# Three PSUM banks for VectorE and five for ScalarE, a new order on every engine, and maxima rows in three transfers

## The chip, the cores and the metric

The kernel runs on one core of one Trainium2 chip. A core has TensorE (PE in the tables, with PEld for its weight loads), VectorE (DVE), ScalarE (ACT), GpSimd (POOL) and SyncE (SP). In this kernel SP computes nothing: it issues DMAs, and ACT issues some between its own instructions (SPq and ACTq in the rows). Each engine works through its own list of instructions strictly in order, and a wait for a semaphore holds up everything behind it on that engine. The time is device microseconds of one execution; less is better.

## The reference, cut to what matters

Two cross-attention layers run one after the other on eight batches of 128 tokens of 256 features.

```
q = x @ Wq + bq ; k = ctx @ Wk + bk ; v = ctx @ Wv + bv      # layer 0: 32 query heads, 8 key heads, of 8
p = softmax(q k^T / sqrt(8) + mask) ; o = (p v) @ Wo + bo
x1 = layernorm(o + x) * gamma + beta
xn = layernorm(x1) * ln1_w + ln1_b                           # layer 1: 16 heads of 16
q = xn @ q_w + q_b ; k, v = ctx @ k_w + k_b, ctx @ v_w + v_b
p = softmax(where(kmask, q k^T / 4, lowest)) ; h = x1 + (p v) @ cproj + b
out = h + gelu(layernorm(h) * ln2_w + ln2_b @ fc + b) @ proj + b      # 256 -> 1024 -> 256
```

All of it is float32.

## The kernel before

One batch of 128 tokens is one tile. Every projection is a float32 matmul. The scores are made in bfloat16 and yet exactly enough: a float32 query or key is split into three bfloat16 parts (`qk_high`, `qk_rest`, `qk_middle`, `qk_low` for layer 0; `k1_*` and `q1_*` for layer 1), the parts are written to HBM (`dq0_write`, `dk0_write`, `dk1_write`, `dq1_write`) and read back stacked on the partitions so that one product with 48 or 96 rows gives the sum of the six partial products (`q0_stack` in two halves `i`, `k0_stack`, `k1_stack`, `q1_stack`). A softmax needs the maximum of each row first, so the scores are made twice. `max0(b, k)` makes those of four heads in one PSUM bank and `top0(b, k)` takes their negated maxima on VectorE into `negm0`; after the eight of a batch `neg0(b)` turns `negm0` on PE, `split0(b)` splits it in three parts into the 96 partitions of `m0p`, and `m0_rows(b)` puts them as three further rows under the stacked queries `QS0`. `exp0(b, k)` then makes the transposed scores less their maximum, and `prob_0(b, k)` takes the exponential on ScalarE. `sums0`, `turn0`, `divide0`, `flip0`, `out0`, `residual0` and two normalisations follow. Layer 1 has the same steps with the index 1 (`max1` has four tiles a batch), then `flipy`, `up` (two halves, 16 matmuls each), `gelu` and `down` (16 matmuls).

PSUM has eight banks. A `Ring` deals them out: `VR` the banks that VectorE empties (`max0`, `max1`, `k1`, `vv`, `neg`, `turn`, `out`, `down`), `AR` those that ScalarE empties (`qk`, `exp`, `sums`, `flip`, `q1`, `up`). The n-th tile of a ring takes bank n modulo the ring's length, and PE waits in `fill` until the tile that had the bank before is read. Both rings have four banks (`NV = NA = 4`).

The order of the work is a list written out by hand for each engine: PE's `opening()` and `program()`, and a list at the end of each of the other engines' blocks. PE's program exists twice, with and without the mask's addition; a flag made from the largest absolute value of the mask (`abs_max` on VectorE, `turn_flag` on PE, `set_flag`) decides between them after the opening. `clamp_mask` on GpSimd readies the mask for the other case.

The gelu's result `hT` has one buffer. `gelu(b, 0)` writes it and so waits for the products of `down(b - 1)`, which read it.

Of the kernel before, what the change touches and what calls it, by code (L numbers as in the profile page):

```python
# [37 lines left out]
NV = 4  # L38
NA = 4
# [36 lines left out]
def build(nc, x, xT, cT, mask, kmask, eye, cols, vecs, wqk, wv, wo, wk1, wq1, wcp, wfc, wpj, out):  # L76
    with ExitStack() as ctx:
# [85 lines left out]
        hT = sb("hT", [P, FC, P])  # L163
# [86 lines left out]
        def _(pe):  # L250
# [99 lines left out]
            def exp0(b, k):  # L350
                if k == 0:
                    pe.wait_ge(S["m0_in"], 16 * (b + 1))
# [46 lines left out]
            def max1(b, k):  # L399
                if k == 0:  # L400
                    pe.wait_ge(S["q1_in"], 48 * (b + 1))
                    pe.wait_ge(S["k1_in"], 48 * (b + 1))
                    pe.wait_ge(S["k1_m"], 16 * (b + 1))
                    if b == 0:
                        pe.wait_ge(S["set_pool"], 2 + NK1)
# [62 lines left out]
            def down(b):  # L468
                pe.wait_ge(S["a_free"], AR.count("up", b, 1))
                if b == 0:  # L470
                    pe.wait_ge(S["in_wpj"], 32)
                tokens_out(fill(VR, "down", b)[:, 0:D], hT, w_pj).then_inc(S["v_full"], 1)
# [6 lines left out]
            def opening():  # L479
                qk(0); k1(0); turn_flag(); qk(1); vv(0); vv(1); k1(1)  # L480

            def program():
                max0(0, 0); max0(0, 1); max0(0, 2); max0(0, 3); max0(0, 4); max0(0, 5); max0(0, 6); k1(2); max0(0, 7); qk(2)
                neg0(0); max0(1, 0); max0(1, 1); max0(1, 2); k1(3); exp0(0, 0); exp0(0, 1); exp0(0, 2); exp0(0, 3); exp0(0, 4)
                exp0(0, 5); max0(1, 3); max0(1, 4); exp0(0, 6); max0(1, 5); exp0(0, 7); max0(1, 6); max0(1, 7); qk(3); sums0(0)
                vv(2); neg0(1); k1(4); max0(2, 0); max0(2, 1); qk(4); max0(2, 2); turn0(0); max0(2, 3); max0(2, 4); max0(2, 5)
                exp0(1, 0); exp0(1, 1); exp0(1, 2); flip0(0); max0(2, 6); max0(2, 7); exp0(1, 3); exp0(1, 4); exp0(1, 5)
                exp0(1, 6); out0(0); neg0(2); exp0(1, 7); k1(5); qk(5); sums0(1); vv(3); max0(3, 0); exp0(2, 0); exp0(2, 1)
                exp0(2, 2); exp0(2, 3); turn0(1); exp0(2, 4); max0(3, 1); max0(3, 2); flipx(0); max0(3, 3); flip0(1); exp0(2, 5)
                exp0(2, 6); max0(3, 4); max0(3, 5); max0(3, 6); exp0(2, 7); max0(3, 7); q1(0); out0(1); sums0(2); neg0(3); k1(6)  # L490
                turn0(2); qk(6); max0(4, 0); max0(4, 1); max0(4, 2); max0(4, 3); flip0(2); max0(4, 4); exp0(3, 0); exp0(3, 1)
                max0(4, 5); exp0(3, 2); exp0(3, 3); out0(2); flipx(1); exp0(3, 4); k1(7); max0(4, 6); max0(4, 7); q1(1); qk(7)
                exp0(3, 5); exp0(3, 6); exp0(3, 7); neg0(4); max1(0, 0); max1(0, 1); max1(0, 2); max1(0, 3); sums0(3)
                max0(5, 0); neg1(0); exp0(4, 0); flipx(2); max0(5, 1); max0(5, 2); turn0(3); exp0(4, 1); exp0(4, 2); exp0(4, 3)
                exp0(4, 4); max0(5, 3); q1(2); max0(5, 4); max0(5, 5); exp0(4, 5); exp0(4, 6); flip0(3); max0(5, 6); exp0(4, 7)
                max0(5, 7); max1(1, 0); exp1(0, 0); exp1(0, 1); exp1(0, 2); exp1(0, 3); max1(1, 1); max1(1, 2); max1(1, 3)
                neg0(5); out0(3); sums1(0); vv(4); turn1(0); neg1(1); max0(6, 0); max0(6, 1); sums0(4); flip1(0); max0(6, 2)
                exp0(5, 0); exp0(5, 1); exp0(5, 2); turn0(4); out1(0); exp0(5, 3); exp0(5, 4); exp1(1, 0); max1(2, 0)
                exp1(1, 1); exp1(1, 2); max1(2, 1); exp1(1, 3); exp0(5, 5); max1(2, 2); exp0(5, 6); max1(2, 3); flip0(4)
                exp0(5, 7); max0(6, 3); sums1(1); vv(5); flipx(3); neg1(2); out0(4); turn1(1); q1(3); sums0(5); max0(6, 4)  # L500
                flip1(1); max0(6, 5); max0(6, 6); exp1(2, 0); exp1(2, 1); exp1(2, 2); exp1(2, 3); out1(1); max0(6, 7); turn0(5)
                flipy(0); sums1(2); vv(6); neg0(6); max0(7, 0); up(0, 0); flip0(5); flipx(4); max0(7, 1); max0(7, 2); up(0, 1)
                max0(7, 3); max0(7, 4); max0(7, 5); turn1(2); flipy(1); max1(3, 0); q1(4); max1(3, 1); max1(3, 2); exp0(6, 0)
                max1(3, 3); flip1(2); exp0(6, 1); exp0(6, 2); max0(7, 6); max0(7, 7); out0(5); neg1(3); exp0(6, 3); exp0(6, 4)
                out1(2); neg0(7); exp0(6, 5); exp0(6, 6); exp0(6, 7); down(0); sums0(6); exp1(3, 0); exp1(3, 1); exp1(3, 2)
                exp1(3, 3); turn0(6); exp0(7, 0); exp0(7, 1); exp0(7, 2); exp0(7, 3); max1(4, 0); max1(4, 1); flipx(5)
# [357 lines left out]
        def _(act):  # L864
# [63 lines left out]
            def m0_rows(b):  # L928
                put_maxima0(act, b)
# [271 lines left out]
```

## Time and the profile before

| what | value |
|---|---|
| time, median of 3 runs | 247.24 us (245.21 to 250.07) |
| the profiled execution: time | 244.02 us |
| the profiled execution: span of its instructions | 242.2 us |
| the profiled execution: mean granted TensorE clock | 0.955 of full speed |

The span runs from the first to the last instruction; 1.8 us of the profiled execution's time lie outside of it. All times in the rows below are microseconds from the start of the span, of this one execution. "PE busy" counts the union of the matmuls' spans.

### The profile page before, as it was taken

The page shows a single profiled execution, that of the slowest core. Times are in us where ns is not written, and L with a number is a line of the kernel's source. Part 1 is how long each engine was busy: PE and PEld are TensorE (multiplying, and loading weights), DVE is VectorE, ACT ScalarE, POOL GpSimd, SP SyncE. Part 2 cuts the span into 40 slices and gives each one's busy share as a digit, 9 for nine tenths or more (in the row PEclk, how much of TensorE's full clock was granted, in tenths as well). Part 3 has the DMA queues.
Part 4 walks back from the last instruction along what each step waited for, and adds up shares of the span by engine and source line. Part 5 has one row for each costly group of instructions (what it writes and reads, how often), then busy time and mean ns, then how long its engine had stood idle before and what let it go on. Part 6 is the DMA issues. An engine that isn't in the chain of part 4 may idle for free.

```text
span 242.2 us, 5278 instructions
## 1 busy us (share of the span) xinstructions
PE 208.8 (86%) x1825; PEld 166.9 (69%) x1825; DVE 147.4 (61%) x383; ACT 136.7 (56%) x323; POOL 76.3 (31%) x112
## 2 busy tenths in 40 slices
PE   8397069969698969969989999999999999989874
PEld 8386055746467837727769875678998898878773
DVE  6749135767489999977778896656833363033000
ACT  2332218556476859427567866886378848842330
POOL 1887243435256571332061043043522010022000
PEclk9779959999799999988999999999999999999998
DMA  6657997968737856551415016021130400000000
GB/s 194 206 133 191 270 194 190 250 162 203 202 86 172 205 136 148 152 145 40 112 54 121 1 34 156 3 45 58 37 88 24 97 26 2 24 0 23 3 24 24
DMA packets 34612, 25.66 MB, mean 106 GB/s; under 512 B 24984, under 2 KB 30488, under 8 KB 34584
## 3 DMA queue, kind: packets, MB, share of 16 engines
q1 hardware_dynamic: 31392, 19.71, 33.9%
q10 hardware_dynamic: 3192, 5.59, 8.2%
q8 instruction: 17, 0.28, 0.5%
q14 instruction: 11, 0.09, 0.1%
HBM read 18.82 MB, written 6.16 MB: 103 GB/s over the span
## 4 chain that ended last, share of the span: by engine, by line
PE 57%; DMA 16%; DVE 7%; ACT 6%; SPq 5%; issue 3%; POOL 3%; ACTq 1%; DVEq 0%
PE VB L272 19%; PE AB L464 11%; DMA QS<-m0p 6%; PE AB L354 4%; PE AB L368 4%; DMA maskq<-in_mask 3%; PE AB L434 3%; PE VB L338 3%; DMA QS<-m1p 3%; PE AB L424 3%; DMA QS<-dq 3%; PE AB L277 2%; PE AB L261 2%; ACT prob L981 2%; PE VB L266 2%
## 5 line engine op out<-in xcount | busy, mean ns | idle before, releaser
L701 DVE TENSOR_REDUCE negm<-VB 128x4 f32<-128x512 f32 x64 | 40.7, 682 | 11.9 <-PE VB L338 11.7
L981 ACT ACTIVATE prob<-AB 128x512 f32<-128x512 f32 x64 | 34.9, 618 | 17.7 <-PE AB L354 17.7
L464 PE MATMUL AB<-yT,w_fc 128*128 128x128 f32 x256 | 31.5, 277 | 0.1
L338 PE MATMUL VB<-KS,QS 96*128 96x128 bf16 x256 | 22.1, 227 | 10.7 <-DMA QS<-dq 9.3
L272 PE MATMUL VB<-w_pj,hT 128*128 128x256 f32 x128 | 29.3, 382 | 2.2 <-ACT hT L1019 2.2
L464 PEld LDWEIGHTS AB<-yT,w_fc 128*128 128x128 f32 x256 | 29.9, 192 | 1.2 <-ACT yT L944 0.5
L338 PEld LDWEIGHTS VB<-KS,QS 96*128 96x128 bf16 x256 | 17.8, 102 | 16.9 <-DMA QS<-dq 10.6
L1019 ACT ACTIVATE hT<-AB,col 128x128 f32<-128x128 f32 x64 | 18.3, 368 | 18.8 <-PE AB L464 18.7
L272 PEld LDWEIGHTS VB<-w_pj,hT 128*128 128x128 f32 x128 | 23.8, 190 | 5.7 <-ACT hT L1019 2.7
L354 PE MATMUL AB<-QS,KS 99*128 99x512 bf16 x64 | 21.4, 405 | 6.8 <-DMA QS<-m0p 6.1
L708 DVE TENSOR_REDUCE negm<-VB 128x4 f32<-128x512 f32 x32 | 20.4, 683 | 2.8 <-PE VB L409 2.6
L835 DVE TENSOR_TENSOR res<-VB,res 128x256 f32<-128x256 f32 x8 | 3.4, 424 | 30.5 <-PE VB L272 30.5
L987 ACT ACTIVATE prob<-AB 128x512 f32<-128x512 f32 x32 | 17.2, 608 | 6.1 <-PE AB L424 6.0
L1136 POOL TENSOR_TENSOR res<-h,vec 128x256 f32<-128x256 f32 x8 | 5.8, 729 | 40.0 <-DVE h L817 39.9
L1087 POOL TENSOR_TENSOR rs<-ve,half 128x1 f32<-128x1 f32 x24 | 13.8, 576 | 13.8 <-DVE ve L667 13.5
L1124 POOL TENSOR_TENSOR q1r<-q,q1p 128x256 f32<-128x256 f32 x8 | 5.4, 674 | 39.7 <-ACT q1p L971 39.6
L368 PE MATMUL AB<-prob,V 128*32 128x512 f32 x128 | 15.4, 598 | 0.9 <-ACT prob L981 0.9
L354 PEld LDWEIGHTS AB<-QS,KS 99*128 99x128 bf16 x64 | 6.1, 101 | 12.6 <-DMA QS<-m0p 6.8
L277 PE MATMUL VB<-cTs,w_k 128*128 128x128 f32 x64 | 10.5, 317 | 3.7 <-DMA w_k<-in_wk 3.7
L277 PEld LDWEIGHTS VB<-cTs,w_k 128*128 128x128 f32 x64 | 9.7, 226 | 4.5 <-issue 3.8
L993 ACT ACTIVATE ot<-AB 128x512 f32<-128x512 f32 x8 | 4.8, 597 | 12.6 <-PE AB L368 12.5
L1083 POOL TENSOR_TENSOR res<-res,vec 128x256 f32<-128x256 f32 x8 | 5.8, 729 | 18.1 <-DMA res<-in_x 12.9
(107 smaller groups left out, 411.1 us busy)
## 6 DMA issues: line engine op xcount, KB each, us to landing
dk<-k1p SPq DMA_DIRECT2D x8, 192.0 KB, 3.2
KS<-dk SPq DMA_DIRECT2D x8, 192.0 KB, 3.0
dq<-q1p SPq DMA_DIRECT2D x8, 192.0 KB, 2.4
QS<-dq SPq DMA_DIRECT2D x8, 192.0 KB, 3.0
dq<-qkp SPq DMA_DIRECT2D x14, 96.0 KB, 3.2
QS<-dq SPq DMA_DIRECT2D x20, 64.0 KB, 2.9
QS<-dq SPq DMA_DIRECT2D x12, 96.0 KB
xTs<-in_xT SPq DMA_DIRECT2D x8, 128.0 KB, 3.5
```

The costliest lines, as they stand in the source:

```text
L272: last = mm(dst, lhs[:, c], w[:, c], start=c == 0, stop=c == chunks - 1, skip_group_check=True)
L277: last = mm(dst, w[:, c, m * P:(m + 1) * P], rhs[:, c], start=m == 0 and c == 0, stop=c == C - 1, skip_group_check=True)
L338: last = mm(bank[:, j * P:(j + 1) * P], QS0[b % 2][0:M0, k * G0 + j], KS0[b % 2][0:M0, k], start=j == 0, stop=not masked, skip_group_check ...
L354: last = mm(bank[:], KS0[b % 2][0:M0E, k], QS0[b % 2][0:M0E, k * G0:(k + 1) * G0], start=True, stop=not masked, skip_group_check=True)
L368: last = mm(bank[j * W:(j + 1) * W, :], V0[b % 2][:, kv], prob0[kv][:].rearrange("p h t -> p (h t)"), start=c == 0, stop=c == 1, skip_grou ...
L464: last = mm(bank[:, m * P:(m + 1) * P], w_fc[:, c, r * P:(r + 1) * P], yT[:, c], start=m == 0 and c == 0, stop=c == C - 1, skip_group_chec ...
L701: v.tensor_reduce(negm0[:, k * TH:(k + 1) * TH], VR.bank("max0", b, k)[:].rearrange("p (g k) -> p g k", g=TH), AX.X, ALU.max, negate=True) ...
L708: v.tensor_reduce(negm1[:, k * TH:(k + 1) * TH], VR.bank("max1", b, k)[:].rearrange("p (g k) -> p g k", g=TH), AX.X, ALU.max, negate=True) ...
L981: a(prob0[k][:].rearrange("p h t -> p (h t)"), AR.bank("exp0", b, k)[:], ACT.Exp).then_inc(S["a_free"], 1)
L987: a(prob1[k][:].rearrange("p h t -> p (h t)"), AR.bank("exp1", b, k)[:], ACT.Exp).then_inc(S["a_free"], 1)
L1019: last = a(hT[:, r], AR.bank("up", b, h)[:, m * P:(m + 1) * P], ACT.Gelu_apprx_tanh, bias=col[:, COL["fc"] + r:COL["fc"] + r + 1])
L1087: g.tensor_tensor(rs[:], ve[:], half[:, 0:1], ALU.pow).then_inc(S[done], 1)
```

## The change

It does the following.

1. `NV` is 3 and `NA` is 5: three banks for VectorE's tiles, five for ScalarE's.
2. `m0_rows(b)` is three transfers of 32 partitions of `m0p` each to one row of `QS0`, each behind its own part of `split0`, in place of one transfer of all 96 partitions behind the last part. `m1_rows(b)`, which had three transfers, waits for each part too.
3. `hT` has two buffers; `gelu(b, 0)` waits for `down(b - 2)`.
4. The mask is the last of the loads that SP issues at the start (it was the fourth of seven), and the identity the last of ACT's (it was the third).
5. Every DMA may now stand in SP's or ACT's list. At the start the write of the first batch's queries moves from SP to ACT, behind `qk_out(1)` and `k1_high(0)`, the second batch's from ACT to SP; the load `vectors` (640 KB) moves to SP, ahead of the third batch's `q0_stack`.
6. The lists are new on all engines; the functions in them are the same, but that `qk_rest(0)` and `qk_low(0)` run on VectorE. `k1_stack(0)` comes after `q0_stack(3, 1)`. One `vv` moves from the opening to the program, and `turn_flag` to the opening's end.
7. `max1` waits for `set_pool` step by step, and `k1_stack` waits for the last transfer of the batch before it.

```diff
-NV = 4
-NA = 4
+NV = 3
+NA = 5
-        hT = sb("hT", [P, FC, P])
+        hT = [sb(f"hT{i}", [P, FC, P]) for i in range(2)]
         def put_maxima0(eng, b):
-            eng.wait_ge(S["m0_split"], 3 * (b + 1))
-            eng.dma_start(QS0[b % 2][M0:M0E], m0p[:]).then_inc(S["m0_in"], 16)
+            for j in range(3):
+                eng.wait_ge(S["m0_split"], 3 * b + j + 1)
+                eng.dma_start(QS0[b % 2][M0 + j:M0 + j + 1], m0p[j * H0:(j + 1) * H0]).then_inc(S["m0_in"], 16)
             def opening():
-                qk(0); k1(0); turn_flag(); qk(1); vv(0); vv(1); k1(1)
+                qk(0); k1(0); qk(1); vv(0); k1(1); turn_flag()
             def program():
-                max0(0, 0); ... max0(0, 6); k1(2); max0(0, 7); qk(2)
-                neg0(0); max0(1, 0); max0(1, 1); max0(1, 2); k1(3); exp0(0, 0); ...
-                ... neg0(2); exp0(1, 7); k1(5); qk(5); sums0(1); vv(3); max0(3, 0); exp0(2, 0); ...
-                flipy(5); turn1(6); exp1(7, 0); exp1(7, 1); exp1(7, 2); down(4); exp1(7, 3); flip1(6); up(5, 0); sums1(7)
-                out1(6); up(5, 1); turn1(7); flip1(7); down(5); flipy(6); out1(7); up(6, 0); up(6, 1); flipy(7); down(6)
-                up(7, 0); up(7, 1); down(7)
+                qk(2); max0(0, 0); ... max0(0, 7); qk(3)
+                neg0(0); k1(2); max0(1, 0); max0(1, 1); max0(1, 2); k1(3); max0(1, 3); max0(1, 4); exp0(0, 0); ...
+                ... neg0(2); k1(4); vv(2); sums0(1); turn0(1); exp0(2, 0); ...
+                down(4); flip1(6); flipy(5); sums1(7); out1(6); turn1(7); up(5, 0); flip1(7); flipy(6); up(5, 1); out1(7)
+                up(6, 0); up(6, 1); flipy(7); down(5); up(7, 0); up(7, 1); down(6); down(7)
         @block.sync
             sp.dma_start(xTs[:, 1], xT[1]).then_inc(S["in_xc1"], 16)
-            sp.dma_start(maskq[:], mask.rearrange("b q k -> q b k")).then_inc(S["in_mask"], 16)
             sp.dma_start(cTs[:, 1], cT[1]).then_inc(S["in_xc1"], 16)
             sp.dma_start(w_v[:], wv).then_inc(S["in_wv"], 16)
             sp.dma_start(vec[:, 0:VB], vecs[0:VB].partition_broadcast(P)).then_inc(S["in_vb"], 16)
+            sp.dma_start(maskq[:], mask.rearrange("b q k -> q b k")).then_inc(S["in_mask"], 16)
-            dq0_write(0); dk0_write(0); load_bias(); k0_stack(0); dk1_write(0); tokens(2); rows_in(0); k1_stack(0); dk0_write(1)
+            dk0_write(0); tokens(2); q0_stack(0, 0); dq0_write(1); tokens(3); k0_stack(1); q0_stack(1, 0); q0_stack(1, 1)
+            tokens(4); m0_rows(0); rows_in(0); dq0_write(2); vectors(); q0_stack(2, 0); k0_stack(2); dk1_write(2); m0_rows(1)
         @block.scalar
-                if h == 0 and b >= 1:
-                    act.wait_ge(S["v_full"], VR.count("down", b - 1))
+                if h == 0 and b >= 2:
+                    act.wait_ge(S["v_full"], VR.count("down", b - 2))
-            qk_out(0); qk_high(0); qk_middle(0); k1_high(0); k1_middle(0); qk_out(1); q0_stack(0, 0); qk_high(1); q0_stack(0, 1)
+            qk_out(0); qk_high(0); qk_middle(0); qk_out(1); k1_high(0); dq0_write(0); qk_high(1); k1_middle(0); k0_stack(0)
```

## Rows read from the trace of the kernel before

**Rows 1.** The page, part 1: busy time, share of the span, instructions.

```profile
PE 208.8 (86%) x1825; PEld 166.9 (69%) x1825; DVE 147.4 (61%) x383; ACT 136.7 (56%) x323; POOL 76.3 (31%) x112
```

**Rows 2.** Windows: stretch, length, busy time by engine, TensorE clock, DMA share, GB/s.

```profile
0.00:20.00 20.00, 14.71 (x81) 13.26 (x81) 13.32 (x35) 6.08 (x14) 13.33 (x21) 0.83 0.67 186
20.00:36.00 16.00, 7.22 (x58) 6.50 (x59) 7.27 (x16) 3.47 (x10) 7.04 (x10) 0.79 0.94 213
36.00:50.00 14.00, 12.69 (x110) 8.47 (x107) 9.56 (x22) 8.64 (x21) 6.17 (x8) 1.00 0.91 218
50.00:70.00 20.00, 16.77 (x121) 11.79 (x122) 13.36 (x34) 13.14 (x31) 6.33 (x9) 0.91 0.64 159
70.00:100.00 30.00, 26.57 (x262) 19.40 (x264) 28.45 (x67) 22.02 (x55) 15.38 (x23) 1.00 0.66 160
100.00:130.00 30.00, 26.76 (x282) 18.59 (x272) 23.11 (x70) 16.25 (x33) 9.45 (x15) 0.94 0.40 100
130.00:200.00 70.00, 69.04 (x643) 58.16 (x643) 44.78 (x121) 48.69 (x114) 15.45 (x24) 1.00 0.23 56
200.00:242.00 42.00, 35.00 (x286) 30.71 (x285) 7.56 (x23) 18.40 (x49) 3.10 (x5) 0.98 0.05 15
```

**Rows 3.** Waits of PE: total us, times, longest.

```profile
PE VB L338 <- DMA QS<-dq: 9.3, 2, 7.8
PE AB L354 <- DMA QS<-m0p: 6.1, 4, 2.2
...
PE AB L424 <- DMA QS<-m1p: 1.5, 2, 1.0
...
PE VB L338 <- DVE negm L701: 0.6, 2, 0.4
```

**Rows 4.** Timeline of the opening: start, duration, instruction, idle before it.

```profile
10.17 2.05 PE L277 MATMUL VB<-cTs,w_k 128*128 128x128 f32 x8 [3.67 <-DMA w_k<-in_wk]
...
10.55 1.22 DVE L652 TENSOR_REDUCE absm<-maskq 128x1 f32<-128x1024 f32 x1 [0.75 <-DMA maskq<-in_mask]
...
11.12 0.92 SPq L203 DMA_DIRECT2D dq<-qkp  x2
...
15.54 0.37 ACT L903 ACTIVATE qk<-AB,col 128x128 f32<-128x128 f32 x1
...
15.88 2.77 POOL L1076 TENSOR_SCALAR maskq<-maskq 128x1024 f32<-128x1024 f32 x1
...
18.29 1.14 PE L338 MATMUL VB<-KS,QS 96*128 96x128 bf16 x16
...
21.34 0.95 ACTq L203 DMA_DIRECT2D dq<-qkp  x2
...
32.50 1.46 PE L338 MATMUL VB<-KS,QS 96*128 96x128 bf16 x12 [7.79 <-DMA QS<-dq]
...
50.75 0.82 PE L354 MATMUL AB<-QS,KS 99*128 99x512 bf16 x3 [1.45 <-DMA QS<-m0p]
```

**Rows 5.** Chain that ended last: maxima rows in flight, one transfer, then three.

```profile
56.65 6.08 DMA QS<-m0p
...
104.48 3.22 DMA QS<-m0p
...
120.72 3.32 DMA QS<-m1p
...
202.82 1.71 DMA QS<-m1p
```

**Rows 6.** Timeline of the tail: PE's last two `down`.

```profile
226.40 3.72 PE L272 MATMUL VB<-w_pj,hT 128*128 128x256 f32 x16 [1.01 <-ACT hT L1019]
...
234.93 3.72 PE L272 MATMUL VB<-w_pj,hT 128*128 128x256 f32 x16 [1.23 <-ACT hT L1019]
```

**Rows 7.** VectorE's maxima of a tile, by form; one `sums0` in PE's timeline.

```profile
L701 DVE TENSOR_REDUCE negm<-VB 128x4 f32<-128x512 f32 x64 | 40.7, 682 | 11.9 <-PE VB L338 11.7
...
87.13 1.93 PE L368 MATMUL AB<-prob,V 128*32 128x512 f32 x16 [0.94 <-ACT prob L981]
```

More of the change, by code:

```diff
@@ new lines, in write_queries1, with stack_keys1 @@
+        def write_queries1(eng, b):
+            eng.wait_ge(S["q1_lo"], b + 1)
+            eng.dma_start(dq1[b].rearrange("j (c d) h t -> (d h) (j c) t", c=C),
+                         q1p[:].rearrange("p j (c t) -> p (j c) t", c=C)).then_inc(S["dq1_w"], 16)
+        def stack_keys1(eng, b):
+            if b >= NK1:
+                eng.wait_ge(S["a_full"], AR.count("exp1", b - NK1, T1 - 1))
+            else:
+                eng.wait_ge(S["set_pool"], 3 + b)
+            eng.wait_ge(S["set_kbd"], 16)
+            eng.wait_ge(S["dk1_w"], 16 * (b + 1))
+            stack_keys(eng, b, dk1[b], KS1[b % NK1], D1, "k1_in")
+            if b >= 1:
+                eng.wait_ge(S["k1_m"], 16 * b)
+            eng.dma_start(KS1[b % NK1][R1:M1], dkb[b].unsqueeze(0).unsqueeze(0).broadcast_to([1, H1, P])).then_inc(S["k1_m"], 16)
@@ new lines, in stack_queries1, with put_maxima1 @@
+        def stack_queries1(eng, b):
+            if b >= 2:
+                eng.wait_ge(S["a_full"], AR.count("exp1", b - 2, T1 - 1))
+            else:
+                eng.wait_ge(S["set_pool"], b + 1)
+            eng.wait_ge(S["dq1_w"], 16 * (b + 1))
+            stack_queries(eng, b, dq1[b], QS1[b % 2], D1, "q1_in")
+        def put_maxima1(eng, b):
+            for j in range(3):
+                eng.wait_ge(S["m1_split"], 3 * b + j + 1)
+                eng.dma_start(QS1[b % 2][M1 + j:M1 + j + 1], m1p[:, j]).then_inc(S["m1_in"], 16)
@@ L486, in program @@
[L486 to L506, printed above, removed]
@@ L929, in m0_rows, with dk1_write, dq1_write, k1_stack @@
                 put_maxima0(act, b)
+            def dk1_write(b):
+                write_keys1(act, b)
+            def dq1_write(b):
+                write_queries1(act, b)
+            def k1_stack(b):
+                stack_keys1(act, b)
+            def q1_stack(b):
+                stack_queries1(act, b)
+            def m1_rows(b):
+                put_maxima1(act, b)
+            def tokens(b):
+                fetch_tokens(act, b)
+            def rows_in(b):
+                fetch_rows(act, b)
+            def vectors():
+                load_vectors(act)
+            def out0_weights():
+                load_out0(act)
+            def query1_weights():
+                load_query1(act)
+            def out1_weights():
+                load_out1(act)
+            def up_weights(c):
+                load_up(act, c)
+            def down_weights(a_):
+                load_down(act, a_)
             def k1_high(b):
@@ L1052, in _ @@
-            gelu(7, 1)
+            qk_out(0); qk_high(0); qk_middle(0); qk_out(1); k1_high(0); dq0_write(0); qk_high(1); k1_middle(0); k0_stack(0)
+            dk1_write(0); qk_middle(1); q0_stack(0, 1); dk0_write(1); qk_out(2); k1_high(1); out0_weights(); k1_middle(1)
+            dk1_write(1); qk_high(2); qk_middle(2); qk_out(3); qk_high(3); k1_high(2); dk0_write(2); k1_middle(2); prob_0(0, 0)
+            prob_0(0, 1); prob_0(0, 2); prob_0(0, 3); prob_0(0, 4); prob_0(0, 5); prob_0(0, 6); qk_middle(3); prob_0(0, 7)
@@ L1054, in _ @@
+            gelu(5, 0); at1_turned(7); y_turned(6); gelu(5, 1); gelu(6, 0); gelu(6, 1); y_turned(7); gelu(7, 0); gelu(7, 1)
         @block.gpsimd
```

297 lines of the change are left out of this document (158 added, 139 removed).

## The prediction

> **What bounds the kernel now.** I read the busy totals first, then the same totals by stretch, then PE's waits, then the timeline of the places they name. PE is busy 208.8 us, far ahead of VectorE's 147.4 and ScalarE's 136.7 [rows 1]. The change takes no matmul away, so a gain can only come out of the time in which PE stands still or runs at less than full clock. The stretches show where that is [rows 2]: 5.3 us idle in the first 20, 8.8 in the next 16, both at a granted clock near 0.8, then 11.2 between 36 and 130, only 1.0 in the 70 us up to 200, and 7.0 after that. From 130 to 200 PE is the bound and an order has nothing to win. Between 70 and 100 VectorE is busy 28.45 of 30 us, PE 26.57: there a second engine is nearly as full. In the opening the DMA engines are: share 0.94 from 20 to 36, 0.91 up to 50. PE's waits put names to the idle time [rows 3]: 9.3 us for the stacked queries, 6.1 for the maxima rows of layer 0 in four waits, 1.5 for those of layer 1. For a bank that VectorE hadn't freed it waited 0.6 us in two waits. So the banks, the headline of the change, are no bound today; the queries' round trip, the maxima rows and the tail are.
>
> **The opening.** Before, the write of the first batch's queries is issued at 11.12 and the first maxima start at 18.29, 7.17 us later [rows 4]. The second batch's write is issued at 21.34, after GpSimd has spent 2.77 us on the mask, and its maxima start at 32.50, 11.16 later, of which PE stands 7.79 [rows 4].
>
> In the new order the first write stands in ACT's list behind `qk_out(1)` and `k1_high(0)`. `qk_out(1)` needs `qk(1)`, which stands on PE behind `k1(0)`, and that waits for its weights. Before, `qk_out(1)` ended at 15.91, 5.74 us after `k1(0)` began [rows 4]; one copy more, at the row's 0.37, puts the write 6.1 us behind the start of `k1(0)`. That start comes earlier, since the weights no longer queue behind the identity (64 KB), nor beside the mask (512 KB): at 186 GB/s [rows 2] 0.35 to 3.2 us earlier; I take 2, nearer the upper end because the mask's load is what lands beside the weights (the reduction that waits for it starts at 10.55, `k1(0)` at 10.17 [rows 4]). Write at 14.3, first maxima at 21.5: 3.2 us later than before (2.0 to 4.8).
>
> The mask itself lands later, by the 608 KB now ahead of it, 3.3 us; with the reduction's 1.22 us [rows 4] and the flag that is done before 20, under cover of the first round trip. Were the write early, the flag would be what is late next.
>
> The second batch's write follows on SP right behind the first stack's issue, and no longer behind the mask's clamp on GpSimd: about 19, between the first write and the first maxima. The way from there is 7.17 us as in the first batch or 11.16 as in the second, so the maxima can start at 26 to 30. VectorE needs 8 x 0.682 = 5.5 us for the first batch's tiles [rows 7], up to 27.0, and one turn and one split of maxima follow. PE is thus ready near 28 and stands 0 to 2 us where it stood 7.79. I take 1.1, so 6.7 won. What speaks for the shorter way: `k1_stack(0)`, the 640 KB of vectors and other loads are put off, out of the stretch with the DMA share of 0.94. Sum of the opening: 3.2 - 6.7 = -3.5 us; the ends are 2.0 - 7.8 = -5.8 and, if nothing of the second wait goes, +4.8.
>
> **The maxima rows.** One transfer took 3.22 to 6.08 us from its issue [rows 5]. For layer 1, which already has three, the last landed 1.71 to 3.32 after its issue was over [rows 5]. An issue is some 0.47 us (two in 0.95 [rows 4]), so the last of three takes 2.2 to 3.8: one to two microseconds less than the single one, and the first two go while the split still runs. Against it: sixteen more issues on a queue, 7.5 us in all, behind which stacks and writes wait; and the new order has less work of PE as cover in places (ahead of `exp0(2, 0)` stand `k1(4)`, `vv(2)`, `sums0(1)` and a turn, where two projections, `sums0`, `vv` and a maxima tile stood). Bounds -6.1 (all four waits go) and +7.5. I take -2.0, a third of the waits: they are what the rows show, while SP's issues fall mostly in time in which PE has other work.
>
> By the Trainium skill (DMA: Bandwidth & Descriptors, Anatomy of one DMA) a transfer has a fixed part of about 2 us, which speaks against cutting one of 24 KB in three; by that rule, if each paid it in turn, the eight batches would lose up to 4 us apiece. The trace disagrees as far as layer 1's rows show: three in flight together end 1.71 us after the last issue. The same page (Why a DMA increments its semaphore by 16 and not by 1) says that the number of DMA engines is the largest up to 16 that divides the slowest dimension of both sides: 3 for the old transfer, 16 for each new one. No run here shows that count; it would put the term nearer -6.1.
>
> **The gelu's two buffers and the tail.** PE's last two `down` waited 1.01 and 1.23 us for the gelu's result [rows 6]. In the new order `down(5)` stands between `up(6)` and `up(7)`, and `down(6)` between `up(7)` and `down(7)`. A `down` is 3.72 us of PE work [rows 6], time enough for the gelu of the layer before it, which the single buffer forbade. Both waits go: -2.2 us. The end that stays is the last `down`, its sum and its store, as before. The bounds are -3.6 (7.0 us idle after 200 less the 3.4 after the last product ends, at about 238.6) and 0, if ScalarE comes late.
>
> **Banks, queues and the rest.** Three banks for VectorE: 0 within the forecast, since bank waits are 0.6 us today [rows 3]; what covers it is the other work of PE between VectorE's tiles, and the price without that cover is a rival below. Five banks for ScalarE gain at most what it holds PE up today, which is less than any row of PE's waits named here, so 0. Thirteen more issues stand in ACT's list, 6 us at 0.47; ScalarE is idle 105 us of the span [rows 1] and PE waits little for it: 0 (up to +6). An ACT queue held by an issue that waits for a write to land holds the exponentials behind it, and PE then has five banks before it stops. `qk_rest(0)` and `qk_low(0)` on VectorE, `vv(1)` in the program, the finer `set_pool` waits: in the opening's estimate or 0.
>
> **The sum.** -3.5 - 2.0 - 2.2 = -7.7 us. The profiled execution took 244.02 us, so 236.3 for one like it. The three timed runs lay higher (median 247.24), and against these the forecast is 239.5 us.
>
> **The rivals.**
> *The opening is not won back* (chance 0.26). The first maxima come 3 to 5 us later and the second batch's queries still take 11 us, because the DMA engines stay as full: on SP the 640 KB of vectors now stand ahead of the third batch's stack, 3.1 us at 213 GB/s [rows 2]. Opening 0, maxima rows 0, tail -2.2: 245.0. For it: the shares of 0.94 and 0.91 [rows 2]. Against: less is asked for before 36 us than was.
>
> *Three banks starve VectorE* (0.16), the slower side. With four banks three tiles can lie filled while VectorE works, 2.05 us of maxima; with three two, 1.36 [rows 7]. Wherever PE does between 1.4 and 2.0 us of other work between two tiles for VectorE (a `sums0` of 1.93 [rows 7], half an `up`, a projection; 19 such places in PE's new list), VectorE runs dry for up to 0.68 us, and where it is the bound, as between 70 and 100, PE pays that later. Price 19 x 0.68 = 13 us: 239.5 + 13 = 252.5. From 12 such places on it eats the whole gain; past 2% slower it needs them all. Against it: VectorE is that full only in 30 of the 242 us, and PE waited 0.6 us for banks. The Trainium skill (Perfetto Trace Analysis, Optimization Strategy) says that consistent bubbles on the engine that should be saturated can mean too few buffers; the rows of before show none of these for VectorE's banks.
>
> *All waits for rows go* (0.12). The opening at its lower end, the maxima rows at theirs: -5.8 - 6.1 - 2.2 = -14.1, or 233.1.
>
> The forecast itself has 0.46.
>
> **How the numbers follow.** The measurement can tell some 2%, 4.9 us here, from no change: faster is below 242.3, slower above 252.2. Faster has the forecast and the last rival, 0.58; the same has 0.26; slower 0.16. The range is 231 to 250 us: it takes in the last rival with 2 us for the runs' own scatter and the first with 5, and leaves out the starved VectorE. The forecast's own range is 236 to 242.
>
> **What would show it.** In the changed kernel's profile: the first maxima near 21.5 us and the second batch's without a wait of more than 2; PE's total wait for the maxima rows below 5 us, the last of the three landing 2.2 to 3.8 us from its issue; the two waits of `down` for `hT` gone, with `down(7)` right behind `down(6)`; PE idle in the opening 3 to 4 us less. The forecast is wrong if PE waits several microseconds for the reductions that free VectorE's banks between 50 and 130, if ScalarE's exponentials wait behind its own DMA issues, or if the opening's DMA share stays at 0.94 with the queries' waits unchanged.

## The result, and the profile after

The changed kernel takes 225.58 us (median of four runs, 224.84 to 228.17) where the kernel before takes 246.23 beside it: ratio 0.925, 95% interval 0.911 to 0.939. Run again later (e15) it took 228.79, ratio 0.931 (0.905 to 0.958). The forecast was 239.5 with a range of 231 to 250. The sign was right, the gain more than twice as large as forecast. Ratios leave out runs that lie more than 1.5% above the fastest of their kernel, so that a few stand a little beside the ratio of the medians, and where one rests on few runs, its interval is wide.

The profiled execution took 224.84 us, 19.2 less than that of before; its span is 223.0. The page's busy totals, against [rows 1]:

```profile
PE 206.7 (93%) x1825; PEld 165.7 (74%) x1825; DVE 150.9 (68%) x385; ACT 136.8 (61%) x323; POOL 75.3 (34%) x110
```

PE does the same 1825 matmuls. It stands idle 16.3 us where it stood 33.4, and is busy 2.1 us less for the same work. The windows say where (columns as in [rows 2]):

```profile
0.00:20.00 20.00, 13.35 (x86) 11.65 (x87) 13.32 (x34) 7.25 (x18) 9.39 (x16) 0.95 0.83 210
20.00:36.00 16.00, 15.07 (x123) 11.27 (x122) 13.14 (x30) 9.01 (x21) 6.59 (x9) 0.85 0.66 166
36.00:50.00 14.00, 10.73 (x63) 7.87 (x60) 7.00 (x15) 6.50 (x13) 3.13 (x4) 0.63 0.46 112
50.00:70.00 20.00, 18.91 (x157) 12.68 (x156) 18.94 (x49) 11.15 (x28) 12.65 (x17) 1.00 0.58 144
70.00:100.00 30.00, 29.34 (x281) 21.22 (x281) 28.17 (x75) 23.47 (x56) 14.40 (x20) 1.00 0.70 167
100.00:130.00 30.00, 29.50 (x313) 23.48 (x313) 28.36 (x72) 22.21 (x51) 9.21 (x14) 1.00 0.66 172
130.00:200.00 70.00, 69.33 (x686) 59.16 (x685) 38.68 (x108) 50.14 (x114) 18.64 (x29) 1.00 0.22 53
200.00:223.00 23.00, 20.43 (x133) 18.38 (x131) 3.27 (x8) 7.10 (x24) 1.24 (x2) 0.99 0.06 19
```

From 50 to 130 PE's idle time falls from 9.9 us to 2.3, and the granted clock, 0.91 and 0.94 in two of the three stretches before, is 1.00 in all. VectorE is busy 28.2 and 28.4 of 30 us in two stretches running, and PE keeps pace with it. From 36 to 50, on the other hand, the clock is lower than before, 0.63. PE's waits (total, times, longest), against [rows 3]:

```profile
PE VB L403 <- DMA QS<-dq: 3.6, 2, 3.1
PE AB L342 <- issue: 2.5, 1, 2.5
PE VB L542 <- issue: 1.2, 1, 1.2
...
PE AB L419 <- DMA QS<-m0p: 0.2, 1, 0.2
```

The queries' waits fell from 9.3 us to 3.6 by the list, the maxima rows' from 6.1 to 0.2, those of layer 1 and those for `hT` are gone from the list. New is 2.5 us in which PE starts its program behind the flag. The timeline of the opening, against [rows 4]:

```profile
6.26 1.13 PE L342 MATMUL VB<-cTs,w_k 128*128 128x128 f32 x8
...
10.41 0.39 ACTq L203 DMA_DIRECT2D dq<-qkp  x1
...
18.56 4.39 PE L403 MATMUL VB<-KS,QS 96*128 96x128 bf16 x32 [0.44 <-DMA QS<-dq]
...
26.11 0.61 PE L403 MATMUL VB<-KS,QS 96*128 96x128 bf16 x8
...
29.38 1.03 PE L419 MATMUL AB<-QS,KS 99*128 99x512 bf16 x4
...
39.45 1.01 PE L403 MATMUL VB<-KS,QS 96*128 96x128 bf16 x8 [3.12 <-DMA QS<-dq]
...
43.12 1.06 PE L419 MATMUL AB<-QS,KS 99*128 99x512 bf16 x2
```

`k1(0)` starts 3.9 us earlier, the first maxima at the same time as before (18.56), the second batch's at 26.11 without a wait, the third batch's with one of 3.12.

To see where the 19.2 us come from, the same piece of work must be compared, not the same microsecond: the lists differ, so PE has done another amount by then. The table takes from the start of a step PE's work that stands ahead of it in its list, counted at full-speed durations (an estimate, good to half a microsecond). What is left is PE's time lost up to there, to waits, gaps and a lower clock. The count leaves out some 8 us of matmuls ahead of `exp0(0, 0)` in either kernel, so every row's "lost" is too large by as much, and only differences are to be read.

| up to the start of | before: start, work ahead, lost | after: start, work ahead, lost | gain so far |
|---|---|---|---|
| `exp0(0, 0)` | 35.8, 7.1, 28.8 | 29.4, 7.7, 21.7 | 7.1 |
| `exp0(1, 0)` | 50.8, 18.7, 32.1 | 43.1, 16.5, 26.6 | 5.5 |
| `exp0(2, 0)` | 62.8, 27.8, 35.0 | 54.6, 24.4, 30.2 | 4.8 |
| `up(0, 0)` | 129.4, 81.9, 47.5 | 110.5, 76.2, 34.3 | 13.2 |
| the end of the last product | 238.7, 183.7, 55.0 | 220.5, 183.7, 36.8 | 18.2 |

Up to the third batch's exponentials 4.8 us are won, of which 3.7 are two waits for maxima rows that the kernel before had there (1.45 ahead of `exp0(1, 0)`, 2.22 ahead of `exp0(2, 0)`). Between these exponentials and the first `up` come 8.4 us. Of the 5.0 behind that, 2.2 are the two waits for `hT`, and 1.0 more comes after the last product. The last two `down` now run as one row:

```profile
213.39 7.07 PE L337 MATMUL VB<-w_pj,hT 128*128 128x256 f32 x32
```

One window for each kernel around that middle piece, before and then after:

```profile
62.77:129.42 66.65, 59.98 (x581) 43.12 (x582) 55.71 (x142) 43.58 (x100) 26.05 (x38) 0.95 0.51 128
```

```profile
54.58:110.51 55.93, 54.71 (x534) 39.40 (x535) 53.27 (x132) 40.94 (x98) 29.59 (x41) 1.00 0.65 161
```

Idle time falls from 6.67 to 1.22 us, 5.4 less. Busy time falls by 5.3, of which 2.3 is work that stands elsewhere in the new list (by the estimate above); the other 3.0 is the clock, 0.95 against 1.00 over 60 us. Before, 3.4 us of this piece's idle time were waits for maxima rows, 2.4 in two for layer 0 and 1.0 for layer 1; after, none is listed. So of the 8.4 us 3.4 are waits for rows, 2.0 other and shorter waits (the longest 0.9, for a `prob`), and 3.0 the clock. Which part of the change took them away is what the experiments ask.

### The profile page after: what moved, and what is told of

The parts are those of the page before. It is cut to its first block, busy times and chain, and to the rows that moved or that the text cites. A ratio compares the mean times of both kernels' runs of the same rounds, so it can differ in the third digit from the quotient of the medians.

```text
span 223.0 us, 5292 instructions
## 1 busy us (share of the span) xinstructions
PE 206.7 (93%) x1825; PEld 165.7 (74%) x1825; DVE 150.9 (68%) x385; ACT 136.8 (61%) x323; POOL 75.3 (34%) x110
## 4 chain that ended last, share of the span: by engine, by line
PE 65%; DMA 14%; DVE 8%; SPq 5%; issue 3%; ACT 3%; POOL 1%; ACTq 0%; DVEq 0%; POOLq 0%
PE VB L337 17%; PE AB L529 11%; PE VB L403 6%; PE AB L419 6%; PE AB L433 5%; DMA QS<-dq 4%; PE AB L342 4%; PE AB L499 4%; PE AB L489 3%; DMA cTs<-in_cT 3%; PE AB L326 3%; PE VB L331 2%; PE VB L474 2%; DMA QS<-m1p 2%; DMA QS<-m0p 2%
## 5 line engine op out<-in xcount | busy, mean ns | idle before, releaser
L1062 ACT ACTIVATE prob<-AB 128x512 f32<-128x512 f32 x64 | 35.5, 611 | 6.9 <-PE AB L419 5.8
L403 PEld LDWEIGHTS VB<-KS,QS 96*128 96x128 bf16 x256 | 19.5, 108 | 13.8 <-DMA QS<-dq 5.1
L403 PE MATMUL VB<-KS,QS 96*128 96x128 bf16 x256 | 25.4, 241 | 4.5 <-DMA QS<-dq 3.6
L419 PE MATMUL AB<-QS,KS 99*128 99x512 bf16 x64 | 22.8, 404 | 0.3 <-DMA QS<-m0p 0.2
L1068 ACT ACTIVATE prob<-AB 128x512 f32<-128x512 f32 x32 | 17.3, 607 | 4.6 <-PE AB L489 4.5
L342 PE MATMUL AB<-xTs,w_qk 128*128 128x128 f32 x64 | 9.8, 301 | 3.6 <-issue 2.5
L342 PEld LDWEIGHTS AB<-xTs,w_qk 128*128 128x128 f32 x64 | 8.8, 209 | 4.4 <-issue 3.0
L474 PE MATMUL VB<-KS,QS 97*128 97x128 bf16 x128 | 11.3, 219 | 0.1
L877 DVE TENSOR_TENSOR h<-VB,res 128x256 f32<-128x256 f32 x8 | 3.4, 420 | 11.7 <-PE VB L337 11.6
L331 PE MATMUL VB<-ident,ot 128*128 128x128 f32 x64 | 10.3, 286 | 1.0 <-ACT ot L1074 0.7
L474 PEld LDWEIGHTS VB<-KS,QS 97*128 97x128 bf16 x128 | 8.6, 98 | 3.1 <-DVE negm L768 0.8
```

Source lines behind the costliest of these rows:

```text
L342: last = mm(dst, w[:, c, m * P:(m + 1) * P], rhs[:, c], start=m == 0 and c == 0, stop=c == C - 1, skip_group_check=True)
L403: last = mm(bank[:, j * P:(j + 1) * P], QS0[b % 2][0:M0, k * G0 + j], KS0[b % 2][0:M0, k], start=j == 0, stop=not masked, skip_group_check ...
L419: last = mm(bank[:], KS0[b % 2][0:M0E, k], QS0[b % 2][0:M0E, k * G0:(k + 1) * G0], start=True, stop=not masked, skip_group_check=True)
L474: last = mm(bank[:, j * P:(j + 1) * P], QS1[b % 2][0:M1, h], KS1[b % NK1][0:M1, h], start=j == 0, stop=True, skip_group_check=True)
L1062: a(prob0[k][:].rearrange("p h t -> p (h t)"), AR.bank("exp0", b, k)[:], ACT.Exp).then_inc(S["a_free"], 1)
L1068: a(prob1[k][:].rearrange("p h t -> p (h t)"), AR.bank("exp1", b, k)[:], ACT.Exp).then_inc(S["a_free"], 1)
```

## The experiments

**The order by itself, and everything but the order.** The main question: the diff has seven points and a new list on every engine. My theory was that the list carries most; the rival, that the transfers, buffers and banks do.

```diff
# e1: the changed kernel's lists with
-NV, NA = 3, 5 ; m0_rows in three ; hT x2 ; mask and identity last
+NV, NA = 4, 4 ; m0_rows in one   ; hT x1 ; mask 4th, identity 3rd
# e2: the lists of before, with the four points above as in the changed kernel
```

> The changed kernel's lists on all engines (with the places of the DMAs in them), but four banks each, one transfer for the maxima rows, one gelu buffer, mask and identity loaded as before. If the order carries the gain (theory 1): 226 to 230 us. If the three transfers carry the maxima rows' 6 us and the gelu buffer its 2 (theory 2): 233 to 236, with 4 to 6 us of PE's waits for the maxima rows back.

> The lists of before with everything else of the change: three and five banks, three transfers, two gelu buffers, mask and identity last. Theory 1: 244 to 248 us, no gain. Theory 2: 238 to 241, PE's wait for the maxima rows falls from 6.1 us to under 2.

Measured: the order alone 236.86 us, ratio 0.957 (0.950 to 0.963); all but the order 256.65, ratio 1.034 (1.025 to 1.042). The four points by themselves make the kernel slower; the lists by themselves give more than half of the gain. The order alone lies above both ranges expected for it (226 to 230, 233 to 236), and its waits for the rows, 2.6 us, below the 4 to 6 of the second. In the middle piece it loses 6.5 us (12.5 before; 4.1 in the changed kernel, 6.0 in its second profile), with one transfer, four banks and one buffer, and the clock is 1.00 from 50 to 200. PE's longest waits of it, of which two are the tail's:

```profile
PE VB L402 <- issue: 3.2, 2, 2.8
PE AB L528 <- ACT yT L1024: 3.0, 1, 3.0
...
PE AB L418 <- DMA QS<-m0p: 2.6, 3, 1.0
PE VB L336 <- ACT hT L1099: 2.3, 1, 2.3
```

What the order does to the waits for rows can be told wait by wait, since the old transfer is kept in e1. In us after the end of the batch's split: when the rows have landed, when PE's other work ahead of the exponentials ends, and PE's wait, which is the difference:

| batch | before: landed, PE free, wait | order alone: landed, PE free, wait |
|---|---|---|
| 1 | 4.3, 2.9, 1.45 | 4.2, 7.0, 0 |
| 2 | 6.1, 3.9, 2.22 | 3.0, 3.8, 0 |
| 4 | 3.5, 3.3, 0.24 | 7.0, 6.1, 1.03 |
| 5 | 6.5, 4.4, 2.19 | 3.0, 6.2, 0 |

In batch 1 more stands on PE ahead of the exponentials, 2.8 us of it a wait for the third batch's stacks. In batch 2 PE's cover is the same and the flight is shorter: 6.08 us at a DMA share of 0.93 (from 1 us before the issue to 3 us after it), 2.99 at 0.51. In batch 5 the issue no longer waits in SyncE's list (3.3 us after the split before, 0.03 now) and PE has 1.8 us more of other work. Batch 4 is held in SyncE's list in the new order (2.2 us), and more work on PE covers most of it.

In the second kernel the old lists meet a mask that comes late, and PE stands 5.7 us for the flag in the opening:

```profile
PE VB L339 <- DMA QS<-dq: 5.8, 2, 5.1
PE VB L478 <- DVE absm L653: 5.7, 1, 5.7
PE AB L355 <- DMA QS<-m0p: 5.0, 3, 3.1
```

Its waits for `negm`, with which VectorE frees banks, are 5.2 us in all where before had 1.5: on the old lists three banks may cost something, which was not tried by itself.

**One point undone at a time, on the new lists.** Banks, transfers, the gelu's buffer, the mask's place:

```diff
# e3                                   # e5
-three m0 transfers, each behind       -NV, NA = 3, 5
- its part of the split                +NV, NA = 4, 4
+one, behind the last part             # e6
# e7                                   -hT x2; gelu(b, 0) waits for down(b - 2)
-mask and identity last                +hT x1; gelu(b, 0) waits for down(b - 1)
+mask 4th, identity 3rd                # e8: three transfers, all behind the last part
```

> The changed kernel with one transfer for the maxima rows. Theory 1: up to 228 us, the new order has cover for the slower transfer. Theory 2: 230 to 232, PE waits 4 to 6 us for the maxima rows.

> The changed kernel with four banks each. If the division of banks carries part of what the order alone lacks (11 us): 228 to 232 us, with PE waiting some microseconds for ScalarE or for a bank. If banks are no bound, as the prediction had it: 225 to 227.

> The changed kernel with one gelu buffer. The prediction's size for it, 2.2 us: 227 to 228.5. If the order leans on the second buffer at more than the two places seen before (the order alone waited 2.3 us for the gelu and 3.0 for yT): 230 to 232.

> The changed kernel with mask and identity loaded where they were. If the weights of k1(0) landing 4 us earlier start the whole opening earlier: 228 to 230 us, PE waits 3 us for w_k and the first maxima start 2 to 4 us later than 18.6. If the stacks' round trip or the flag hides it: 225 to 227.

> The changed kernel with three transfers for layer 0's maxima rows that all wait for the last part of the split. If the gain of three over one (4 us) is that the first two go early: 227 to 230. If it is that small transfers land sooner: 225 to 226.5.

| undone | median us | ratio to before, 95% |
|---|---|---|
| three transfers (e3) | 229.78 | none given |
| banks (e5) | 227.17 | 0.921 (0.910 to 0.932) |
| gelu's second buffer (e6) | 237.44 | 0.953 (0.938 to 0.968) |
| mask and identity last (e7) | 229.18 | 0.922 (0.910 to 0.933) |
| early start of the three (e8) | 230.69 | 0.925 (0.910 to 0.941) |

The changed kernel has 0.925 and 0.931. Only the gelu's buffer can be told from it: all four runs without it (234.42 to 241.04) lie above all twelve of the changed kernel (224.84 to 231.54), though the intervals of the ratios touch. Without it the kernel is back at the ratio of the order alone (0.957), far above both ranges expected (up to 232). The order with the second buffer and nothing else was not run. Its tail, from the profile:

```profile
218.61 6.77 PE L529 MATMUL AB<-yT,w_fc 128*128 128x128 f32 x32 [3.02 <-ACT yT L1025]
225.22 3.62 PE L337 MATMUL VB<-w_pj,hT 128*128 128x256 f32 x16
231.16 5.41 PE L337 MATMUL VB<-w_pj,hT 128*128 128x256 f32 x16 [2.32 <-ACT hT L1100]
```

`gelu(6, 0)` waits on ScalarE for `down(5)`, which the new order puts late, and holds what stands behind it there: the copies that make `yT` for `up(7)`. PE waits 3.02 and 2.32 us, and in this execution `up(7)` then runs at half speed, 6.77 us for the 32 matmuls that take 3.73 in the changed kernel; the mean granted clock from 213.7 to 225.2 is 0.70. By the ratios the second buffer is worth 2 to 3% on the new order, which was written for it. On the old one it has to come with a new tail to be worth anything (in e2 both waits for `hT` are still there, 2.2 us; the new tail is below).

The mask's early place is seen in the trace of e7 all the same, if not in the ratio: `k1(0)` starts at 9.20, the first write at 14.88 and the first maxima at 24.19, against 6.26, 10.41 and 18.56. That profile is of its slowest run, 236.26 us.

**Three transfers on the old lists, and the price of one against three.** First the three alone in the kernel before (e4). Then the queue as suspect: the rows issued by ScalarE right ahead of the first exponential, out of SyncE's list, in one transfer (e9) and in three (e13).

```diff
# e4, and e13 on top of e9
-one transfer of 96 partitions of m0p behind the last part of the split
+three of 32 partitions, each behind its own part
# e9, ScalarE's list and SyncE's
-prob_0(b, 0)
+m0_rows(b); prob_0(b, 0)
-m0_rows(b)          # SyncE, eight times
```

> The kernel before with three transfers alone. Theory 1: 245 to 247 us. Theory 2: 240 to 242, the four waits for the maxima rows (6.1 us) nearly gone.

> The kernel before with the maxima rows of layer 0 issued (one transfer) from ACT's list, right ahead of the first exponential of the batch, and taken out of SP's list. If PE waits for them because they stand in SP's queue behind the stacks: PE's wait for m0p falls from 6.1 us to under 2.5 and the time by 4 to 8 us. If the transfer itself is the wait, or the DMA engines are full: m0p stays at 4 to 7 us and the time within 2 us of before.

> The kernel before with the maxima rows issued from ScalarE's list right ahead of the first exponential, as in the run that put one transfer there, but in three transfers, each behind its own part of the split. There PE waited 28.7 us for the rows in eight waits, 3.6 apiece, so this prices one transfer against three with no SyncE queue and no cover in between. If three land earlier than one (2.4 us from the issue of the last by the changed kernel's median, where one took 3.2 to 6.1), each wait shrinks by 1 to 2 us: 13 to 21 us of waits in all and a time of 258 to 268. If three pay more in issues than they save in flight, the waits stay at 27 to 31 us and the time at 274 to 280.

Measured: e4 250.68 us, ratio 1.013 (1.008 to 1.017), 7.1 us of waits for the rows where one transfer had 6.1. e9 277.14, ratio 1.107 (1.094 to 1.121). e13 281.57, ratio 1.155 (1.114 to 1.196). e9 does not test my theory, that SyncE's queue made the rows late: ScalarE comes to them 1.4 to 5.8 us after the end of the split, 3.7 on the mean. The trace of before answers it: SyncE issued the rows within 0.1 us of the split's end in five batches, 0.5 and 1.3 us after it in two, and only in batch 5 much later, 3.3. But in e9 and e13 PE waits in every batch, so that they measure each flight. PE's waits and the second batch's rows, one transfer:

```profile
PE AB L354 <- DMA QS<-m0p: 28.7, 8, 5.8
```

```profile
53.34 0.76 ACTq L245 DMA_DIRECT2D QS<-m0p  x1
...
57.79 1.46 PE L354 MATMUL AB<-QS,KS 99*128 99x512 bf16 x3 [2.91 <-DMA QS<-m0p]
```

and three:

```profile
PE AB L355 <- DMA QS<-m0p: 27.4, 8, 4.7
```

```profile
53.68 0.53 ACTq L246 DMA_DIRECT2D QS<-m0p  x1
54.25 1.29 ACTq L246 DMA_DIRECT2D QS<-m0p  x2
...
58.81 1.46 PE L355 MATMUL AB<-QS,KS 99*128 99x512 bf16 x3 [3.56 <-DMA QS<-m0p]
```

From the first issue to the exponential's scores it is 4.45 us with one, 5.13 with three. Over the eight batches the chain of waits has one transfer from its issue to its landing at 2.80 to 7.11 us, mean 4.57, and the last of three at 1.92 to 6.70, mean 3.73. The last of three does fly 0.84 us less than the single one, but two issues of about 0.6 us stand ahead of it. From the first issue on three land 4.95 us later on the mean, one 4.57. So the sum is level, 28.7 and 27.4 us of waits. Three can only win if the first two issues run under the split, and e8, which denies them that, cannot be told from the changed kernel. The three transfers are worth nothing that these runs can show.

The Trainium skill (DMA: Bandwidth & Descriptors, Anatomy of one DMA) gives a transfer issued by GpSimd a fixed part of about 2 us; the shortest of the three-part rows, issued by SyncE and ScalarE, are near it with 1.8 us from issue to landing in e13 and 1.9 in the changed kernel. By the Trainium skill's rule for the number of engines (same page, Why a DMA increments its semaphore by 16 and not by 1) the single transfer has 3 engines and each of the three 16. The completion marks in the traces agree: the single transfer leaves one soon after its issue and three at its landing (in e9's second batch at 54.55, then 56.51, 57.74 and 57.74), each of the three leaves 16. For all that, 4.57 against 3.73 us is the whole difference in flight that the runs show.

e9 shows one thing more. Against the profile of before PE's idle time grows by 21.9 us (33.4 to 55.3), and its busy time for the same 1825 matmuls by 14.3 (208.8 to 223.1): the mean granted clock fell from 0.955 to 0.882. The other runs of e9 have 0.889 to 0.906, those of before on that chip 0.935 to 0.956. In e9 the waits cost more than their length.

**Moving one wait, or the loads of the opening, in the old lists.** If the waits for rows are the loss, taking one away should pay. In SyncE's list of before the rows of batch 5 were issued at 104.48 [rows 5], 3.3 us after their split was done, behind three other entries (e14). And the loads that fill the DMA engines from 20 to 50 can be put later, on the old lists (e12), or the vectors alone on the new (e11).

```diff
# e14, SyncE's list of before
-rows_in(7); k1_stack(4); dq1_write(2); q0_stack(6, 1); m0_rows(5); q1_stack(2); m1_rows(1)
+rows_in(7); m0_rows(5); k1_stack(4); dq1_write(2); q0_stack(6, 1); q1_stack(2); m1_rows(1)
# e12, ScalarE's list and SyncE's of before
-load_vectors(); load_out0(); q0_stack(1, 0); q0_stack(1, 1)
+q0_stack(1, 0); q0_stack(1, 1); load_vectors(); load_out0()
-k1_stack(0); dk0_write(1); ... m0_rows(0); k1_stack(1)
+dk0_write(1); ... m0_rows(0); k1_stack(0); k1_stack(1)
# e11, SyncE's list after
-vectors(); q0_stack(2, 0); k0_stack(2); dk1_write(2); m0_rows(1)
+q0_stack(2, 0); k0_stack(2); dk1_write(2); m0_rows(1); vectors()
```

> The kernel before with one entry of SyncE's list moved: the maxima rows of batch 5 ahead of k1_stack(4), dq1_write(2) and q0_stack(6, 1). The last part of that split was done near 101.1 and the issue came at 104.48, 3.4 us later, behind those three; PE then waited 2.19 us. If a wait for rows is worth its face value or more to the end, the time falls by 2.2 to 3.5 us against the kernel before, ratio 0.986 to 0.991. If VectorE, full in that stretch, or a later wait takes it back, the ratio is 1.00 within half a per cent.

> The kernel before with the vectors and w_o behind the second batch's query stacks in ACT's list and k1_stack(0) behind the first maxima rows in SP's. If loads that were not yet needed made the second batch's 7.8 us wait: the wait falls under 4 us and the time by 3 to 6. If the round trip itself is that long: no change.

> The changed kernel with the 640 KB of vectors issued on SP behind the third batch's stacks and the second batch's maxima rows in place of ahead of them. If the wait of 3.1 us for the third batch's stack comes from these 640 KB, and the low clock from 36 to 50 us from that wait: 220 to 223 us, the wait gone and the clock there above 0.8. If the DMA engines are full anyway: 225 to 227.

e14 took 251.14 us where the kernel before has a median of 247.59 on that chip (ratio 1.039, 1.027 to 1.052; by the medians 1.014): not faster. Its opening is slower too, in places that the edit doesn't touch (3.9 us lost more up to `exp0(2, 0)`), and that share is not the edit's. But the middle, which holds the edit, loses 16.5 us against 12.5, and the rows show how. SyncE and then PE:

```profile
106.51 0.83 SPq L245 DMA_DIRECT2D QS<-m0p  x1
...
109.40 0.58 SPq L550 DMA_DIRECT2D dq<-q1p  x1
110.08 4.28 SPq L216 DMA_DIRECT2D QS<-dq  x6
114.41 1.79 SPq L583 DMA_DIRECT2D QS<-m1p  x3
```

```profile
110.69 0.81 PE L354 MATMUL AB<-QS,KS 99*128 99x512 bf16 x3
...
117.37 0.61 PE L424 MATMUL AB<-QS,KS 100*128 100x128 bf16 x4 [4.13 <-DMA QS<-m1p]
```

The exponentials of batch 5 start without a wait, as meant. But now SyncE issues layer 1's write at 109.40 and right behind it two stacks, 4.28 us for six issues, the second of which waits for that write to land, and the rows `m1_rows(1)` stand behind these until 114.41. PE waits 4.13 us for them, more than the 2.19 won. So this one move doesn't mend the old lists: the wait goes to the next entry that stands behind it.

e12 took 250.57, ratio 1.008 (1.000 to 1.015): the second batch's wait falls from 7.79 us to 3.85, as the first theory had it, but the first and third batches now wait 2.1 and 2.3, the queries 8.3 in all, and the rows 8.3 in five. There a wait that goes comes back in another place.

e11 took 228.48, ratio 0.922 (0.915 to 0.930), and its theory fell: the vectors do not make the third batch's wait. The list puts 1.0 us to the queries in place of 3.6, but PE stands 2.44 us at the same place, under "issue", and starts there at 39.09 where the changed kernel starts at 39.45. The stacks of the changed kernel, then of e11:

```profile
31.98 1.07 SPq L216 DMA_DIRECT2D QS<-dq  x3
33.16 1.04 SPq L223 DMA_DIRECT2D KS<-dk  x3
```

```profile
32.30 1.07 SPq L216 DMA_DIRECT2D QS<-dq  x3
33.47 1.03 SPq L223 DMA_DIRECT2D KS<-dk  x3
...
39.09 0.61 PE L403 MATMUL VB<-KS,QS 96*128 96x128 bf16 x8 [2.44 <-issue]
```

With the vectors ahead of them or behind, the stacks go out at the same time, at the end of `exp0(0, 7)` (31.95 and 32.26): the third batch's stacks go into the first of two buffers, which the first batch's exponentials read until then. The keys' stack lands last, at 39.36 and 39.00, and PE starts 0.09 us later in both.

**The tail on the old lists.**

```diff
-hT x1   -turn1(7); flip1(7); down(5); flipy(6); ...; flipy(7); down(6); up(7, 0); up(7, 1); down(7)
+hT x2   +turn1(7); flip1(7); flipy(6); ...; flipy(7); down(5); up(7, 0); up(7, 1); down(6); down(7)
```

> The kernel before with two gelu buffers and down(5), down(6) put where the changed kernel has them in PE's and VectorE's lists. The tail's term of the prediction: both waits of down for hT gone, 2.2 us less than before (1.5 to 3.6). If the gelu's buffer is worth the 10 us that the changed kernel loses without it: 237 to 240.

Measured: 244.2 us, ratio 0.984 (0.973 to 0.996). The waits for `hT` are gone and the last two `down` run as one row:

```profile
229.29 7.07 PE L272 MATMUL VB<-w_pj,hT 128*128 128x256 f32 x32
```

**A yardstick and a version to beat both.** The changed kernel once more (e15), and it with four banks each and the vectors late (e16).

> The changed kernel as it is, as the yardstick of the runs on this chip: ratio 0.915 to 0.935 if the time it was given at first holds.

> The changed kernel with four banks for each engine and with the vectors behind the first rows of batch 1 on SyncE: the two edits that each gave the lowest ratios beside it (0.921 and 0.922), together. If either is worth anything, the ratio is below that of the changed kernel on this chip by over 0.005. If what PE waits for only changes its name, as in the run with the late vectors alone, the two ratios agree within 0.01.

e15: 228.79 us, 0.931 (0.905 to 0.958). e16: 225.59, 0.926 (0.906 to 0.945), its lowest run 222.58. The intervals overlap nearly whole; nothing here beats the changed kernel by more than can be measured.

## Why the prediction was right or wrong

**What bounds the kernel** was read rightly: PE's standing time, in the places that its waits name, and not the banks. Undoing the banks alone costs nothing (e5), so on the new lists three banks do not starve VectorE, and the slower rival falls: the waits for `negm` in the changed kernel are some tenths of a microsecond, with VectorE busy 28 of 30 us.

**The step that failed** is the term of the maxima rows, "I take -2.0, a third of the waits". Nearly all of them went: 6.1 to 0.2 us for layer 0 and 1.5 to none for layer 1, 7.4 in sum. Four things in that step were wrong. It credited the gain to the three transfers, "one to two microseconds less than the single one"; measured, the last of three flies 0.84 us less and the two issues ahead of it cost about 1.2. (The 1.71 and 3.32 us of [rows 5] it took from the end of the issue; they count from its start, so that the last of three is 1.7 to 3.3 and not 2.2 to 3.8; 1.9 to 4.4 in the changed kernel.) It held the new order against the gain, "less work of PE as cover in places"; that is so ahead of `exp0(2, 0)`, 3.8 us after the split against 3.9, but ahead of `exp0(4, 0)` and `exp0(5, 0)` there are 6.1 and 6.2 under the order alone where 3.3 and 4.4 were, and ahead of `exp0(2, 0)` the flight got shorter. In the changed kernel `exp0(2, 0)` comes 5.5 us after `neg0(2)`, 2.8 sooner than before, and starts 0.05 us after the rows have landed, with PE at work until then; and the rows of batch 5, held 3.3 us by SyncE before, go out at 90.97, while their split ends. The order alone, with one transfer, leaves 2.6 us of waits for rows and cuts what the middle loses from 12.5 us to 6.5, and e2 and e4 show no gain of the transfers without it. And the sum had no term for the clock, though it began with "less than full clock": in the middle 5.4 us of idle time went, and 3.0 came back as clock on top.

The measured 19.2 us, in the forecast's terms: 1.1 of the opening (forecast 3.5), 7.4 of the rows (2.0), 3.2 of the tail (2.2), and 7.5 that no term had: 3.0 of clock and 2.0 of other waits in the middle, 2.5 between the first `up` and the tail. The rival "all waits for rows go" had the rows right; its 233.1 took the opening at its best, -5.8, and is still 7.5 above the measured time. I gave it 0.12 and a low end of the range 2 us below it.

**The opening** was forecast at -3.5. Up to the third batch's exponentials 4.8 us are won, but 3.7 of them are the rows' waits there, which leaves 1.1. That is inside the bounds, but several parts were off, and some of them cancelled. The weights came 3.9 us earlier in this pair of traces, not 2, and the write stood 4.15 us behind `k1(0)`, not 6.1, so it went out at 10.41 and not 14.3, and the first maxima came at 18.56 and not 21.5. (Over all runs `k1(0)` starts at 6.3 to 7.3 with the mask last and at 8.6 to 10.2 with the mask early, 2.3 apart on the mean, so that the 2 was a good guess.) The second batch's wait went altogether, as forecast. What the forecast missed is the third batch's stacks: held until `exp0(0, 7)` has read their buffer, they cost 3.12 us of waiting, and from 36 to 50 the granted clock is 0.63; of the gain of 7.1 us at the first exponentials 5.5 are left at the second batch's, with 1.45 of rows in them. The rival "the opening is not won back" blamed the vectors ahead of that stack; e11 shows that moving them leaves a wait of 2.44 us at the same place and the time where it was.

**The tail** was forecast at -2.2 by the two waits for `hT`. Both are gone, `down(7)` stands right behind `down(6)`, and the end after the last product, which the forecast left as before, is 1.0 us shorter: about -3.2. On the old lists the same edit gave a ratio of 0.984 (e10), some 4 us by the medians with an interval that takes in 2.2. The step held; its size was a little low.

**The banks and the mask's place**: 0 in the forecast beside the opening's sum, and by the ratios nothing that can be told from 0 in e5 and e7. ScalarE's thirteen more issues weren't tried by themselves; the one wait of PE for ScalarE that the changed kernel's list of waits has is 0.7 us. On the old lists, though, the mask's place costs: in e2 PE waits 5.7 us for the flag. The forecast's remark that the flag would be "what is late next" if the write came early is borne out in a milder form: the write came 3.9 us earlier than forecast, and PE stood 2.5 us at the start of its program behind the flag.

**What stays open.** How long one transfer of 24 KB flies, 2.8 to 9.1 us, goes with how full the DMA engines are. There are 56 such transfers in the seven kernels that keep the single one (before, e1, e3, e9, e10, e12, e14). The 17 with a DMA share of 0.8 or more, from 1 us before the issue to 3 us after it, took 6.0 us on the mean (3.3 to 9.1), the other 39 took 3.4 (2.8 to 6.8). That is read off and not tried, and 6.84 us at a share of 0.59 (e3) fits badly. What moved the 2.0 us of other waits in the middle and the 2.5 between the first `up` and the tail was not taken apart; and the second profile of the changed kernel, 6.0 us lost in the middle, says that some 2 us there are scatter between executions.

## What to carry to other kernels

Where every engine runs a list written by hand, a new order is the change, and the buffers and transfers that come with it are its conditions: forecast it by walking each awaited result from its producer through the queue that issues it to its consumer in both lists, not by pricing the edits that have a name. Price a wait on PE above its length wherever the granted clock in its window is below 1.00 (e9: 14.3 us of clock on 21.9 of idle time). And before a single wait is mended, read what stands behind the moved entry in its queue, for that is where the wait goes next.

## What was not expected of the hardware

- Waiting time on PE lowers the clock of the work around it: 21.9 us more of idle time came with 14.3 us more for the same matmuls (e9, mean granted clock 0.882 against 0.955). With single waits of at most 1.0 us the clock was 1.00 from 50 to 200 us, in the changed kernel and under the order alone.
- A transfer of 24 KB cut in three, all issued behind the split, lands 0.4 us later than in one piece (4.95 against 4.57 us from the first issue, means of eight batches), though the last part by itself flies 0.84 us less.
- The same loads in another order, at the start, brought the first weights 2.3 us earlier on the mean of nine runs each (3.9 in the two profiles above), although the DMA engines' share in those 20 us rose from 0.67 to 0.83.
